# Normalised rows from x on ScalarE, and the gated sum on POOL, in the stretches between four scans

### Which function is being tuned?

```
xn = layernorm(x)                          # per token: mean, variance over 256
# first layer, attention part
rms = sqrt(mean(xn*xn) + 1e-6)
xr  = norm_weight * xn / rms
delta = soft_clamp(softplus(xr @ W_delta + b_delta))
Bp, C = xr @ W_B, xr @ W_C
s   = scan over 2048 steps (256 x 16 states) of xr, delta, Bp, C  + D_skip * xr
# first layer, feed-forward part
g   = silu(square(relu(xn @ Ws1)) @ Ws2 + routed part)
x   = x + s * g
# second layer (attention and experts) starts from
xn  = layernorm(x);  q, k, v, gate logits = xn @ ...
```

### Which lines change?

VectorE no longer makes `x0`. It makes three small columns instead: the product of both scales (6), and minus mean times each scale (7, 8). ScalarE makes `xr` straight from x with scale 6 and bias 7, and later `x0` from x with scale 1 and bias 8, two tiles after each of its eight delta evictions. The sum x + gated y goes from sixteen VectorE operations of one tile to four POOL operations of four tiles, and VectorE takes the statistics of a group of four one group later.

```diff
@@ -107,7 +107,7 @@
                 x1 = io.x1[done:done + 1, :, :].rearrange("o (i p) d -> p (o i) d", p=P)
                 for g in range(2):
                     rows = bass.ts(g, 8)
-                    sp.wait_ge(s.x1, 8 * (g + 1))
+                    sp.wait_ge(s.x1, 2 * (g + 1))
                     sp.dma_start(x1[:, rows, :], m.x[:, rows, :]).then_inc(s.stored, 16)
                 for g in range(4):
                     sp.wait_ge(s.v_out, 4 * (g + 1))
@@ -310,15 +310,14 @@
                     dve.wait_ge(s.pmv, TILES)
                     dve.tensor_tensor(psm[:, 3, :], psm[:, 2, :], pm[:, :, 1], ALU.mult).then_inc(s.pms, 1)
 
-                def prep_norm():
-                    for i in range(TILES):
-                        if not first:
-                            dve.wait_ge(s.silu, i // 4 + 1)
-                        dve.tensor_scalar(x0[:, i, :], xp[:, i, :], pm[:, i, 0:1], psm[:, 1, i:i + 1],
-                                          ALU.subtract, ALU.mult).then_inc(s.x0, 1)
-                        if i == 1:
-                            dve.wait_ge(s.proot, 2)
-                            dve.reciprocal(psm[:, 5, :], psm[:, 4, :]).then_inc(s.prr, 1)
+                def prep_scales():
+                    dve.wait_ge(s.proot, 2)
+                    dve.reciprocal(psm[:, 5, :], psm[:, 4, :]).then_inc(s.prr, 1)
+                    dve.wait_ge(s.prr, 1)
+                    dve.tensor_tensor(psm[:, 6, :], psm[:, 1, :], psm[:, 5, :], ALU.mult).then_inc(s.prr, 1)
+                    dve.wait_ge(s.prr, 2)
+                    dve.scalar_tensor_tensor(psm[:, 7, :], pm[:, :, 0], -1.0, psm[:, 6, :], ALU.mult, ALU.mult).then_inc(s.prr, 1)
+                    dve.scalar_tensor_tensor(psm[:, 8, :], pm[:, :, 0], -1.0, psm[:, 1, :], ALU.mult, ALU.mult).then_inc(s.prr, 1)
 
                 def sums(g):
                     if g == 0 and nxt is not None:
@@ -327,11 +326,10 @@
                     for i in range(4 * g, 4 * g + 4):
                         dve.wait_ge(s.turned_y, i // 2 * 2 + 2)
                         dve.tensor_tensor(sig[:, i, :], sig[:, i, :], m.bank[i // 2 % 4][:, (i % 2) * D:(i % 2 + 1) * D], ALU.mult).then_inc(s.g, 1)
+
+                def sum_stats(g):
+                    dve.wait_ge(s.x1, g + 1)
                     for i in range(4 * g, 4 * g + 4):
-                        dve.wait_ge(s.g, i + 1)
-                        dve.tensor_tensor(m.x[:, i, :], m.x[:, i, :], sig[:, i, :], ALU.add).then_inc(s.x1, 1)
-                    for i in range(4 * g, 4 * g + 4):
-                        dve.wait_ge(s.x1, i + 1)
                         dve.bn_stats(m.stats[:, i, :], m.x[:, i, :]).then_inc(s.stats, 1)
                     for i in range(4 * g, 4 * g + 4):
                         dve.wait_ge(s.stats, i + 1)
@@ -350,7 +348,7 @@
 
                 def soft_abs():
                     if not first:
-                        dve.wait_ge(s.x1, TILES)
+                        dve.wait_ge(s.x1, 4)
                     for k in range(KD):
                         dve.wait_ge(s.zb, 4 * (k + 1))
                         dve.scalar_tensor_tensor(t1[:, k, :], m.lnd[:, k, :], -1.0, m.lnd[:, k, :], ALU.mult, ALU.max).then_inc(s.t_abs, 1)
@@ -485,7 +483,7 @@
 
                 if first:
                     prep_stats()
-                    prep_norm()
+                    prep_scales()
                     soft_abs()
                     split_high()
                     soft_plus()
@@ -496,8 +494,11 @@
                     inputs()
                     shared_prob()
                 elif nxt is None:
-                    for g in range(4):
-                        sums(g)
+                    for g in range(5):
+                        if g < 4:
+                            sums(g)
+                        if g:
+                            sum_stats(g - 1)
                     norm()
                     values_out()
                     choose()
@@ -542,9 +546,14 @@
 
                 def prep_rms():
                     for i in range(TILES):
-                        act.wait_ge(s.prr, 1)
-                        act.wait_ge(s.x0, i + 1)
-                        act.activation(xr[:, i, :], x0[:, i, :], ACT.Identity, scale=psm[:, 5, i:i + 1]).then_inc(s.xr, 1)
+                        act.wait_ge(s.prr, 4)
+                        act.activation(xr[:, i, :], xp[:, i, :], ACT.Identity, scale=psm[:, 6, i:i + 1], bias=psm[:, 7, i:i + 1]).then_inc(s.xr, 1)
+
+                def rows_x(lo, hi):
+                    for i in range(lo, hi):
+                        if not first:
+                            act.wait_ge(s.silu, i // 4 + 1)
+                        act.activation(x0[:, i, :], xp[:, i, :], ACT.Identity, scale=psm[:, 1, i:i + 1], bias=psm[:, 8, i:i + 1]).then_inc(s.x0, 1)
 
                 def evac_r():
                     for n in range(8):
@@ -652,7 +661,9 @@
                     prep_roots()
                     prep_rms()
                     evac_r()
-                    biased(0, 8)
+                    for j in range(8):
+                        biased(j, j + 1)
+                        rows_x(2 * j, 2 * j + 2)
                     bc_out()
                     bc_high()
                     evac_x(0, 8)
@@ -699,6 +712,10 @@
                     four = bass.ts(g, 4)
                     pool.wait_ge(s.sig, g + 1)
                     pool.tensor_tensor(sig[:, four, :], sig[:, four, :], m.nat[:, four, :], ALU.mult).then_inc(s.silu, 1)
+                for g in range(4):
+                    four = bass.ts(g, 4)
+                    pool.wait_ge(s.g, 4 * (g + 1))
+                    pool.tensor_tensor(m.x[:, four, :], m.x[:, four, :], sig[:, four, :], ALU.add).then_inc(s.x1, 1)
                 pool.wait_ge(s.xn, TILES)
                 for k in range(2):
                     pool.wait_ge(s.base_ok, 2 * k + 1)
@@ -970,7 +987,7 @@
         sb("alog", [P, KD, NS]); sb("ainv", [P, KD, NS]); sb("adec", [P, KD, NS])
         sb("carry", [P, KD, NS])
         sb("stats", [P, TILES, 6]); sb("mv", [P, TILES, 2]); sb("small", [P, 6, TILES]); sb("tsmall", [P, 4, TILES])
-        sb("pmv", [P, TILES, 2]); sb("psmall", [P, 6, TILES])
+        sb("pmv", [P, TILES, 2]); sb("psmall", [P, 9, TILES])
         sb("wq", [P, KD, D]); sb("wk", [P, KD, D]); sb("wvg", [P, KD, VW])
         sb("bq", [P, KD]); sb("bk", [P, KD]); sb("bvg", [P, VW])
         sb("before", [P, P]); sb("eid", [P, E1]); sb("count", [P, E1, TILES])
```

### What did one profiled run look like?

The page is one execution under the profiler, slowest core; times in us unless marked ns, Lnnn a source line. Parts: engine busy times, 40 slices in busy tenths (PEclk is TensorE's granted clock), DMA queues, the critical chain, the costliest instruction groups (busy, mean ns, idle before and its releaser), DMA issues. The chain is left out here.

```text
span 5408.2 us, 91453 instructions
## 1 busy us (share of the span) xinstructions
PE 4820.1 (89%) x32593; PEld 2257.0 (42%) x32593; DVE 4229.3 (78%) x4887; ACT 3471.1 (64%) x6262; POOL 1706.7 (32%) x1163
## 2 busy tenths in 40 slices
PE   5768768778774999998999999999999999999995
PEld 3224225225223888887333333333333333333334
DVE  4997997997996223222999989999999999999996
ACT  5765765766662111112888878888888888888881
POOL 1873982983883222222333330100001000010005
PEclk8998998998997999999999999999999999999997
DMA  2403503003004655553222232211122111221116
GB/s 84 137 1 129 168 0 110 31 1 103 23 1 151 200 191 186 194 190 131 80 72 77 70 96 55 55 35 34 34 51 57 37 35 34 50 54 40 35 34 189
DMA packets 355048, 439.98 MB, mean 81 GB/s; under 512 B 172340, under 2 KB 305400, under 8 KB 343480
## 3 DMA queue, kind: packets, MB, share of 16 engines
q1 hardware_dynamic: 311800, 225.45, 15.0%
q0 software_dynamic: 42784, 208.59, 11.6%
HBM read 289.52 MB, written 145.96 MB: 81 GB/s over the span
## 5 line engine op out<-in xcount | busy, mean ns | idle before, releaser
L1589 DVE TENSOR_REDUCE at_mpart<-at_ps 128x1 f32<-128x1024 f32 x2048 | 2412.0, 1220 | 268.0 <-PE at_ps L1482 250.9
L1574 ACT ACTIVATE at_E<-at_ps 128x512 f32<-128x512 f32 x4096 | 2124.0, 600 | 465.8 <-PE at_ps L1494 455.9
L1494 PE MATMUL at_ps<-at_qs,at_ks 98*128 98x512 bf16 x4096 | 1241.2, 385 | 3.8 <-DMA at_qs<-at_mrow 3.7
L1502 PE MATMUL at_ps<-at_E,at_vst 128*32 128x256 f32 x16400 | 1098.1, 385 | 0.0
L1494 PEld LDWEIGHTS at_ps<-at_qs,at_ks 98*128 98x128 bf16 x4096 | 314.8, 97 | 800.2 <-ACT at_E L1574 599.2
L1480 PE MATMUL at_ps<-at_ks,at_qs 64*128 64x512 bf16 x2048 | 633.2, 384 | 5.1 <-DVE at_mpart L1589 4.0
L1482 PE MATMUL at_ps<-at_kb,at_qb 64*128 64x512 bf16 x2048 | 633.2, 384 | 0.0
L857 POOL TENSOR_TENSOR l_work<-l_work 128x1024 f32<-128x1024 f32 x256 | 604.4, 2361 | 79.0 <-DVE l_work L866 70.6
L1502 PEld LDWEIGHTS at_ps<-at_E,at_vst 128*32 128x32 f32 x16400 | 428.0, 109 | 408.8 <-ACT at_E L1574 203.1
L753 PE MATMUL l_ps<-l_bc,l_sel 96*128 96x512 bf16 x1024 | 313.3, 395 | 279.2 <-DVE l_work L866 126.7
L1308 ACT ACTIVATE at_late<-at_ps 128x256 f32<-128x256 f32 x288 | 110.4, 383 | 639.3 <-PE at_ps L1251 639.3
(11 more groups left out here) (239 smaller groups left out, 4941.9 us busy)
## 6 DMA issues: line engine op xcount, KB each, us to landing
at_ks<-kp SPq DMA_DIRECT2D x396, 64.0 KB
xd<-l_zero SPq DMA_DIRECT2D x4, 5120.0 KB, 33.3
yd<-l_zero SPq DMA_DIRECT2D x4, 5120.0 KB, 33.5
at_qs<-qp SPq DMA_DIRECT2D x132, 128.0 KB
at_qb<-qp SPq DMA_DIRECT2D x132, 128.0 KB
qp<-l_work SPq DMA_DIRECT2D x32, 384.0 KB, 3.0
kp<-l_work SPq DMA_DIRECT2D x32, 384.0 KB, 2.9
ot<-at_osb SPq DMA_DIRECT2D x516, 17.0 KB
```

The lines of the kernel that those rows point to most:

```text
L1494: pe.matmul(S[chunk_bank(u, l)], m.ks[0:STACK + 2, j, bass.ts(kt, P)], m.qs[0:STACK + 2, j, half * QB + hf * BANK:half * QB + (hf + 1) * B ...
L1502: mm = pe.matmul(O[32 * q:32 * q + 32, :], m.vst[:, par, 2 * sl + kk, :], m.E[:, sl % 4, kk, bass.ts(q, QG)], start=(sl == 0 and kk == 0), ...
L1574: act.activation(m.E[:, sl % 4, c // 2, bass.ts(c % 2, BANK)], S[chunk_bank(u, l)], ACT.Exp, scale=SCALE).then_inc(s.ex, 1)
L1589: dve.tensor_reduce(m.mpart[:, job:job + 1], ring[n % 2].rearrange("p a b -> p (a b)"), AX_X, ALU.max).then_inc(s.ring_free, 1)
```

### What were the times without the change?

| | before |
|---|---|
| median of 3 runs | 5400.34 us (5395.7 to 5404.44) |
| profiled execution, its own time | 5409.98 us |
| its span in the trace | 5408.2 us |
| TensorE matmuls busy | 4820.1 us, 89% |
| VectorE busy | 4229.3 us, 78% |
| ScalarE busy | 3471.1 us, 64% |
| POOL busy | 1706.7 us, 32% |
| mean granted TensorE clock | 0.964 |
| one turnover in the middle (done 0, nxt 1) starts | 385.8 us |
| the last turnover (done 3) starts | 1625.3 us |

### Did it help?

The edit hardly moved the run time (+0.42%).

The changed kernel took 5425.45 us (median of 8 runs, 5418.59 to 5428.96) beside 5403.23 us for the kernel before in the same series (5395.7 to 5409.03): ratio 1.0042, 95% interval 1.0031 to 1.0053. That is 22 us slower, where no change had been forecast. The profiled execution of the change has a span of 5433.2 us, that of before 5408.2 us.

A forecast was written before the change was run, and what follows sets the result against it. In the middle stretches VectorE was taken to wait for TensorE's y transposes, queued behind delta matmuls that follow ScalarE's scaled rows. Sum: 5400.3 + 1.8 (four stretches) - 2.2 (last stretch) = 5400 us, range 5393 to 5408.

The forecast's parts named there:

- the sixteen scaled rows keep their 6.50 us: Around the scans, ScalarE's sixteen scaled rows, ahead of the delta matmuls, were to start 0.45 us later but still take 6.50 us.
- 0.45 us for each of four stretches: Later start of ScalarE's scaled rows in the first and three middle stretches; +1.8 us in all.
- what is untouched to keep its time: Attention and experts, most of the span, were called untouched by the change; the sum gave them no term.
- Three small operations: Three more tiny VectorE operations after the reciprocal, about 0.15 us each, were to delay ScalarE's scaled rows by 0.45 us.
- The removal of sixteen normalised rows from VectorE gains nothing: In the middle stretches these rows (14 of them 4.51 us) were hidden by VectorE's 5.39 us wait for y transposes.
- The extra rows hide behind the delta evictions: Two extra ScalarE rows of 0.41 us behind each 0.69 us eviction were to fit in 1.03 us of idle time.
- The later sums are covered by VectorE's 2.08 us of idle time: Second half: POOL's adds finish the statistics 1 to 1.5 us later, within VectorE's idle time before the first value tile.
- The last stretch saves 2 us: After the last scan, with POOL's adds, the last statistics were to start near 1647.1 instead of 1649.27.
- POOL's silu products had held VectorE's adds up: Last stretch: VectorE's first adds took 6.52 us, not 1.42, ending with POOL's silu products.
- The named way to slower: Extra rows not hidden, or POOL and VectorE clashing: four stretches each grow 6 us, giving 5425 us; slower had chance 0.07.

### Why was the prediction wrong?

The main cause: TensorE spent more time at its low clock, and the slower scaled rows on ScalarE brought that on. A stretch here is one turnover with the scan behind it. Of the three middle stretches of the profiled execution, all with the same instructions, one took 414.3 us with 58.0 us at the low clock (1.2 GHz, half speed), two took 425.4 and 425.8 us with 81.9 us at it. These two make 22 of the 25.0 us by which the profiled executions differ (1.5 + 12.3 + 1.4 + 12.4 - 2.2 - 0.4).

What started it lies on the path that sets when TensorE can start. Each ScalarE operation that makes a scaled row (`xr`, 128x256) took 587 ns instead of 492 once it read a bias column beside its scale column, and the sixteen of a stretch took 7.98 us instead of 6.50 us. With three more small VectorE operations ahead (0.33 us more waiting) the delta matmuls started up to 23.7 us into a stretch instead of 21.9. By itself that lengthens a stretch by only 1.4 to 1.5 us.

Shown by runs: the rows of the change alone, with the sums left on VectorE, took 5426.09 us beside 5404.95 for the kernel before; the POOL sums alone 5407.55, not told apart from it; the change with its scaled rows moved to VectorE (5.26 us for the sixteen) 5401.78 beside 5404.87. A delay of 1.6 us per stretch in the kernel before, with nothing of the change, cost 14.0 us (7.6 to 18.9) where it adds only 6.5 itself.

Point by point:

- That the sixteen scaled rows keep their 6.50 us: this is the step that failed first; they took 7.98 us. It was taken from a row whose operation reads one column; the new one reads two. With only the bias column left out of the change they took 6.50 us again. The Trainium skill ("ScalarE: Activation LUTs", section "What ACT_TABLE_LOAD costs") says that each column operand of an activation adds about 93 ns; the trace agrees, with 587 to 492 ns. By 95 ns x 16 = 1.5 us for each of four stretches the sum would have been about 5406 us instead of 5400: still inside the range that was given, and still 20 us short. (3 us of these are the starting point: the sum began at 5400.3, and the kernel before took 5403.23 in the series of the change.)
- Beside the saving in the last turnover the sum had only 0.45 us for each of four stretches, so it took delays simply to add up and what is untouched to keep its time; the answer of TensorE's clock was put at nothing, without a reason. This is the step that failed most. Direct delay, four times 1.4 to 1.5 us, less 2.2 us in the last turnover, is about 3.5 us; in the profiled execution the other 22 us are the two stretches at the lower mean clock. If both long stretches divide as the one that was cut up does, about 14 of those 22 us lie in the scans, which the change does not touch. The Trainium skill ("TensorE: Matmul & The Clock Gate", section "What's actually happening") says that the hardware judges activity on a schedule that does not begin with the kernel, so that switching points vary between runs; the trace agrees in so far as the clock fell at 5.0 us into the two long middle stretches and at 6.3 us into the short one, with equal work in all three.
- Three small operations cost 0.45 us by estimate; measured 0.33 us.
- The removal of sixteen normalised rows from VectorE gains nothing: right, as VectorE only waits longer. VectorE's wait for the second half of the y transposes grew from 5.39 to 15.13 us.
- The extra rows hide behind the delta evictions: right, but with 0.05 us to spare. Their operation also reads two columns, so two cost 1.08 us and not 0.82, and the idle time ahead of each eviction was 1.03 us. With them in place and the bias column left out of the scaled rows, the profiled middle stretches took 413.0 to 413.4 us, as before.
- The later sums are covered by VectorE's 2.08 us of idle time: right; 1.11 us of it were left.
- The last stretch saves 2 us, since POOL's silu products had held VectorE's adds up: right, 2.22 us; the last statistics even start 3.0 us earlier. That POOL's running operations stretched these adds is read from both ending together before, and no run tests it by itself.
- The named way to slower had the time (5425 us) but not the way: it had each of four stretches grow by 6 us through the extra rows or a clash of POOL and VectorE, and the runs show neither. That its number matched is luck.

What stays open: why one execution meets the long pattern in two middle stretches and another in one. The traces show a first link. Before, the clock falls 5.0 us into a middle stretch and is back at 22.1 us, just behind the first delta matmuls; with these matmuls 1.6 to 1.8 us later and the same fall, it is back only at 25.5 us. In the change and in its rows alone, the stretches that begin so are the long ones (three), and those where the clock falls at 6.3 or 6.4 us are the short ones (three). That is a comparison of six stretches; no run moved the fall itself. It is not the whole rule: with a mere delay of 1.6 us all three stretches begin so and are 416.4 to 419.8 us long, and with the scaled rows on VectorE a long and a short stretch begin alike. What decides on the further falls in the scan is not known.

Nor is a late start the only way to a long execution. With the bias column left out, four of ten took 5434 to 5440 us, at a mean granted clock of 0.961 where the other six had 0.965 to 0.967; and two of 27 executions of the kernel before itself took 5423 to 5424 us, at 0.963 where most had 0.965 or 0.966. No run held TensorE busy through its idle stretches, so the clock as the carrier of the 11 us rests on these comparisons: 23.9 us more at half speed, and 11.0 us more time.

### What carries over to other kernels?

Before an operation is moved or fused on ScalarE, count the columns it reads and time it by a row of the same form: here the operation with a scale and a bias column was slower than the one with a scale alone (587 to 492 ns), and on the path that feeds TensorE it was paid in full. If VectorE is idle at that point, try such rows on it: here sixteen with the same scale and bias took 5.26 us on it and 7.98 us on ScalarE.

Where TensorE has idle stretches between dense ones, a small shift ahead of it can be answered by more low-clock time, in places that the change doesn't touch: here 1.5 us became 12.3 us in two stretches of three. Cut a profile at a repeated point and compare equal stretches of one execution, with their granted clock, before looking for a cause in the code; look at the spread of the executions and not at the median alone; and give a forecast for such a kernel a range of the size that equal stretches can differ by, times their number.

### What was not expected of the hardware?

- Equal work, 950 matmuls and the same instructions on every engine, took 414.34 us in one stretch and 425.37 and 425.79 us in its neighbours of the same execution; the rest of the machine was busy for the same time, and the clock was 0.93 and 0.90.
- A delay costs more than itself: 6.5 us of pure delay in all cost 14.0 us (7.6 to 18.9). Twice the delay cost 17.7 us (12.4 to 22.7), by the medians far less than twice as much.
- One kernel, the change without its bias column, took 5394 to 5409 us in six executions and 5434 to 5440 us in four, and the mean granted clock (0.965 to 0.967, and 0.961) tells the two groups apart.
- A second column operand costs ScalarE 95 ns per operation (587 to 492 ns for 128x256). Rows of the same form, with two columns, took VectorE 5.26 us for sixteen and ScalarE 7.98 us.
